# Differential attention with experts: scores of two heads at once in the row halves of TensorE

**Profiler page.** How to read it: one execution, slowest core, us unless ns; L and a number is a source line. 1 busy time by engine, 2 the same in 40 slices (tenths; PEclk the granted TensorE clock), 3 DMA queues, 4 the chain that set the end, 5 groups by cost and what they waited for, 6 DMA issues and landing times.

```text
span 742.2 us, 18185 instructions
## 1 busy us (share of the span) xinstructions
PE 679.7 (92%) x5378; PEld 490.8 (66%) x5411; DVE 408.6 (55%) x874; ACT 348.3 (47%) x830; POOL 347.0 (47%) x554
## 2 busy tenths in 40 slices
PE   0999579999999999999986899999999999999991
PEld 0555345555555555555533799999999999999990
DVE  5676888888888888888847522332223322233210
ACT  0332257766666666666673142333333433334330
POOL 9343045555555555555566324344443444444421
PEclk9999889999999999999998999999999999999997
DMA  5469622313132313232117611212212122121124
GB/s 174 159 220 314 197 80 61 100 58 100 58 100 58 100 58 96 63 88 70 56 41 255 231 28 30 35 28 42 35 29 35 28 42 35 28 35 28 35 24 127
DMA packets 55997, 62.79 MB, mean 85 GB/s; under 512 B 7191, under 2 KB 48247, under 8 KB 55942
## 3 DMA queue, kind: packets, MB, share of 16 engines
q1 hardware_dynamic: 40662, 41.33, 17.5%
q0 software_dynamic: 8704, 10.37, 8.7%
q10 hardware_dynamic: 6608, 10.81, 4.7%
HBM read 39.84 MB, written 24.33 MB: 86 GB/s over the span
## 4 chain that ended last, share of the span: by engine, by line
PE 84%; DVE 7%; DMA 3%; issue 2%; ACT 2%; SPq 1%; POOL 0%; DVEq 0%; ACTq 0%; POOLq 0%
PE bank L1332 28%; PE bank L1224 11%; PE bank L1167 11%; PE bank L1355 10%; PE bank L1211 9%; PE bank L1169 4%; PE bank L1181 3%; PE bank L1234 2%; PE bank L1311 2%; PE bank L1243 1%; DVE mx L911 1%; PE bank L1325 1%; PE bank L1353 1%; DMA sums<-d_all,idx 1%; DVE big L882 1%
## 5 line engine op out<-in xcount | busy, mean ns | idle before, releaser
L911 DVE TENSOR_REDUCE mx<-bank 128x1 f32<-128x384 f32 (+3 forms) x352 | 207.7, 636 | 42.8 <-PE bank L1169 41.3
L805 ACT ACTIVATE shared<-bank 128x512 f32<-128x512 f32 (+1 forms) x352 | 180.2, 553 | 86.0 <-PE bank L1211 48.5
L840 ACT ACTIVATE d_all<-bank,b12T 128x128 f32<-128x128 f32 x312 | 89.1, 369 | 151.0 <-PE bank L1332 151.0
L1332 PE MATMUL bank<-d_all,x_all 128*128 128x128 f32 x1248 | 145.7, 275 | 0.1
L1332 PEld LDWEIGHTS bank<-d_all,x_all 128*128 128x128 f32 x1248 | 142.4, 192 | 0.4 <-ACT d_all L840 0.4
L1167 PE MATMUL bank<-shared,big 125*128 125x384 bf16 (+3 forms) x512 | 129.1, 303 | 9.9 <-DVE mx L911 8.1
L626 POOL TENSOR_SCALAR_AFFINE_SELECT shared<-shared 128x512 f32<-128x512 f32 x128 | 80.8, 639 | 93.7 <-ACT shared L805 92.7
L1111 DVE COPY d_all<-bank 128x256 f32<-128x256 f32 x39 | 16.6, 425 | 174.5 <-PE bank L1325 174.5
L1211 PE MATMUL bank<-big,shared 128*128 128x256 bf16 (+3 forms) x480 | 110.3, 297 | 1.4 <-ACT shared L805 0.9
L1169 PE MATMUL bank<-causal,identb 128*128 128x128 bf16 x512 | 98.7, 221 | 0.0
L1167 PEld LDWEIGHTS bank<-shared,big 125*128 125x128 bf16 x512 | 49.4, 98 | 70.3 <-DVE mx L911 60.5
(11 more groups left out here) (161 smaller groups left out, 683.7 us busy)
## 6 DMA issues: line engine op xcount, KB each, us to landing
big<-in_L_ffn_W ACTq DMA_DIRECT2D x16, 512.0 KB, 3.7
big<-q_stack SPq DMA_DIRECT2D x64, 96.0 KB, 2.2
shared<-k_stack SPq DMA_DIRECT2D x64, 96.0 KB, 2.2
shared<-in_L_ffn_W SPq DMA_DIRECT2D x8, 512.0 KB, 8.1
q_stack<-big SPq DMA_DIRECT2D x8, 384.0 KB, 3.1
k_stack<-big SPq DMA_DIRECT2D x8, 384.0 KB, 3.3
x_all<-in_L_attn_x SPq DMA_DIRECT2D x4, 512.0 KB, 9.1
q_stack<-big SPq DMA_DIRECT2D x8, 256.0 KB, 3.2
```

Of the source, the lines that this page charges most:

```text
L805: act.activation(pt[kb][:, h0:h0 + heads, :], src, ACT.Exp, scale=SCALE).then_inc(exp_done, 2 if last and n == M_AT - 1 else 1)
L840: ins = act.activation(hT[layer][:, q, c, :], bank[2 * layer + q][:, c * P:(c + 1) * P], ACT.Gelu, bias=b12T[:, bass.ds((layer * NE + e) * ...
L911: dve.tensor_reduce(mx[:, r % 2, h0:h0 + heads, t], src, X, ALU.max).then_inc(s_read, 2 if first and n == O_AT - 1 else 1)
L1332: mm = pe.matmul(o[:, c * P:(c + 1) * P], w[:, k * H + c * P:k * H + (c + 1) * P], rows[:, k, :], start=(k == 0), stop=(k == chunks - 1))
```

**Starting point.**

| what | value |
|---|---|
| three runs | 742.48, 743.71, 743.81 us; median 743.71 us |
| span of the profiled execution | 742.2 us |
| PE, DVE, ACT, POOL busy in the span | 92%, 55%, 47%, 47% |
| chain that ended last, PE / DVE / DMA | 84% / 7% / 3% |
| 120 to 280 us (attention): PE, DVE, ACT, POOL busy | 159.08, 132.79, 111.15, 89.28 of 160 us |
| granted TensorE clock, 120 to 280 us | 1.00 |

**Computes.**

```python
# B, T, D = 4, 512, 256; 16 heads; 8 experts, 2 of them for each token
xn = layernorm(x)
q1, k1, q2, k2, v = split(xn @ Wqkv)            # q, k: 8 wide, v: 16 wide
A1 = causal_softmax(q1 @ k1.T / sqrt(8)) @ v    # per batch and head
A2 = causal_softmax(q2 @ k2.T / sqrt(8)) @ v
attn = rmsnorm(A1 - lam * A2) * c @ Wproj
ffn = sum over the two chosen experts of weight * W3(gelu(W2 gelu(W1 xn)))
out = x + attn + ffn
```

**Patch.** A head keeps its 48 rows (51 with the maxima) in one half of TensorE's rows, so that two heads stand in the two halves and no rows are zeros. A product of scores is two matmuls of 64 rows or fewer, one in each half, that write two banks. The causal mask is added by four matmuls of 64 rows instead of two of 128. The A scores use two slots of two banks each, and one reduction takes the maxima of both banks: 6 instead of 11 for a unit. The B products come in 6 pairs for 12 exponentials, two pairs ahead of the unit's own step. One bank holds V's results in place of two. The turned maxima and the turned result share one A slot, at the X of the new ORDER. The maxima go into q by two DMAs. The fills of the rings with zeros are gone. All sizes of the data stay.

```diff
-        ORDER = "AABABABmBABoBBAAVABVAABABVBV"
-        OUT_AT = 3
-        B_AHEAD = 3
-        assert ORDER.count("A") == ORDER.count("B") == NG
...
-        A_BANKS, B_BANKS = (bank[0], bank[1], bank[7]), (bank[2], bank[3], bank[5])
-        V_BANKS = (bank[4], bank[6])
-        NS = NG + 1
-        O_AT = ORDER[:ORDER.index("o")].count("A")
-        M_AT = ORDER[:ORDER.index("m")].count("B") + B_AHEAD
...
+        A_GROUPS = [(t, j, n, P * (t + 1)) for t, pieces in enumerate((((0, 2),), ((0, 2),), ((0, 1), (1, 1)),
+                                                                       ((0, 1), (1, 1)))) for j, n in pieces]
+        B_GROUPS = [(kb, s, j, n, T - P * kb) for kb, pieces in enumerate((((0, 1), (1, 1)), ((0, 1), (1, 1)),
+                                                                           ((0, 2),), ((0, 2),)))
+                    for j, n in pieces for s in range(2)]
+        NA, NB = len(A_GROUPS), len(B_GROUPS)
...
+        ORDER = "ABAXvBABAvBABvvAB"
+        B_AHEAD = 4
+        assert ORDER.count("A") == NA and ORDER.count("B") == NB // 2
+
+
+        A_BANKS = (banks[:, 0:1024], banks[:, 6 * 512:8 * 512])
+        B_BANKS = (bank[2], bank[3], bank[5])
+        V_BANK = bank[4]
+        NS = NA + 1
+        X_AT = ORDER[:ORDER.index("X")].count("A")
...
+        def a_slot(r, n):
+            return A_BANKS[(NS * r + n) % 2]
...
             def load(i, r):
 
-                if not (isinstance(i, int) and 4 * i + r < 3):
-                    sp.wait_ge(exp_done, NS * (4 * i + r - 2) + 3)
+                if not (isinstance(i, int) and 4 * i + r < 4):
+                    sp.wait_ge(exp_done, NB * (4 * i + r - 3) + 3)
...
                 for s in range(2):
-                    rows = slice(STACK * s, STACK * (s + 1))
-                    sp.dma_start(q_ring[rows, r, 2 * s:2 * s + 2, :], heads(q_stack, s)
+                    rows = slice(HALF * s, HALF * s + STACK)
+                    sp.dma_start(q_ring[rows, r, :, :], heads(q_stack, s)
                                  ).then_inc(unit_in[r], 16)
                     sp.dma_start(k_ring[rows, r, :, :], heads(k_stack, s)).then_inc(unit_in[r], 16)
...
             def put_max(i, r):
 
-                sp.wait_ge(exp_done, NS * (4 * i + r) + M_AT + 1 + 3)
-                sp.dma_start(q_ring[MAX_AT:P, r, :, :], mT[:, r % 2, :]).then_inc(max_rows[r], 16)
+                sp.wait_ge(mT_ready, 4 * i + r + 1)
+                for s in range(2):
+                    sp.dma_start(q_ring[HALF * s + STACK:HALF * s + DEPTH, r, :, :], mT[6 * s:6 * s + 6, r % 2, :]
+                                 ).then_inc(max_rows[r], 16)
...
-            pool.memset(q_ring[:, :, :, :], 0.0).then_inc(rings_set, 1)
-            pool.memset(k_ring[:, :, :, :], 0.0).then_inc(rings_set, 1)
...
             pool.wait_ge(consts, CONSTS)
-            pool.wait_ge(rings_set, 2)
-            for r in range(4):
-                pool.dma_start(k_ring[MAX_AT:P, r, :, :], minus1[0:3, :].rearrange("p (j n) -> p j n", j=2)
-                               ).then_inc(minus_in, 16)
+            for s in range(2):
+                for r in range(4):
+                    pool.dma_start(k_ring[HALF * s + STACK:HALF * s + DEPTH, r, :, :],
+                                   minus1[0:3, :].rearrange("p (j n) -> p j n", j=2)).then_inc(minus_in, 16)
...
             def copy_mT(i, r):
-                act.wait_ge(st_ps, NS * (4 * i + r) + M_AT + 1)
-                act.activation(mT[:, r % 2, :], B_BANKS[M_AT % 3][0:12, 0:T // 2].bitcast(BF16), ACT.Copy
-                               ).then_inc(exp_done, 1)
+                act.wait_ge(mT_ps, 4 * i + r + 1)
+                act.activation(mT[:, r % 2, :], a_slot(r + 1, X_AT)[0:12, 512:512 + T // 2].bitcast(BF16), ACT.Copy
+                               ).then_inc(mT_ready, 1)
...
             def copy_outT(i, r):
 
                 act.wait_ge(pv_done, KB * (4 * i + r) + KB)
-                act.activation(outT[:, (r + 1) % 2, :], V_BANKS[(r + 1) % 2][:, :], ACT.Copy).then_inc(outT_ready, 1)
+                act.activation(outT[:, (r + 1) % 2, :], V_BANK[:, :], ACT.Copy).then_inc(outT_ready, 1)
...
+            def exps(i, r, g):
+
+                kb, s, j, heads, w = B_GROUPS[g]
+                act.wait_ge(st_ps, NB * (4 * i + r) + g + 1)
+                if g == 0 or B_GROUPS[g - 1][0] != kb:
+
+                    act.wait_ge(pv_done, KB * (4 * i + r) + kb + 1)
+                src = B_BANKS[g % 3][:, 0:w * heads].rearrange("p (h n) -> p h n", h=heads)
+                h0 = 2 * s + j
+                act.activation(pt[kb][:, h0:h0 + heads, :], src, ACT.Exp, scale=SCALE).then_inc(exp_done, 1)
...
             def step(i, r, tail):
                 last = tail and r == 3
-                for g, (kb, h0, heads, w) in enumerate(B_GROUPS):
-                    n = b_place(g)
-                    if n == M_AT + 1 and not last:
+                load_weights(i, r)
+                copy_outT(i, r)
+                for g in range(B_AHEAD, NB + B_AHEAD):
+                    if g == B_AHEAD + 2 and not last:
                         copy_mT(i + (r + 1) // 4, (r + 1) % 4)
-                    if g == OUT_AT:
-                        load_weights(i, r)
-                        copy_outT(i, r)
-                    act.wait_ge(st_ps, NS * (4 * i + r + 1) + n + 1)
-                    if g == 0 or B_GROUPS[g - 1][0] != kb:
-
-                        act.wait_ge(pv_done, KB * (4 * i + r) + kb + 1)
-                    src = B_BANKS[n % 3][:, 0:w * heads].rearrange("p (h n) -> p h n", h=heads)
-                    act.activation(pt[kb][:, h0:h0 + heads, :], src, ACT.Exp, scale=SCALE
-                                   ).then_inc(exp_done, 2 if last and n == M_AT - 1 else 1)
+                    if g < NB:
+                        exps(i, r, g)
+                    elif not last:
+                        exps(i + (r + 1) // 4, (r + 1) % 4, g - NB)
...
             def maxima(i, r, g, first=False):
-                t, h0, heads, w = A_GROUPS[g]
+                t, j, heads, w = A_GROUPS[g]
                 n = a_place(g)
                 dve.wait_ge(s_ps, NS * (4 * i + r) + n + 1)
-                src = A_BANKS[n % 3][:, 0:w * heads].rearrange("p (h n) -> p h n", h=heads)
-                dve.tensor_reduce(mx[:, r % 2, h0:h0 + heads, t], src, X, ALU.max
-                                  ).then_inc(s_read, 2 if first and n == O_AT - 1 else 1)
+                src = a_slot(r, n).rearrange("p (s n) -> p s n", s=2)[:, :, 0:heads * w]
+                src = src.rearrange("p s (j n) -> p s j n", j=heads)
+                to = mx[:, r % 2].rearrange("p (s j) t -> p s j t", s=2)[:, :, j:j + heads, t]
+                dve.tensor_reduce(to, src, X, ALU.max).then_inc(s_read, 2 if first and n == X_AT - 1 else 1)
...
             def normalize(i, r, alone=False):
 
-                dve.wait_ge(s_ps, NS * (4 * i + r + 2) + (NS if alone else O_AT + 1))
+                dve.wait_ge(s_ps, NS * (4 * i + r + 2) + (NS if alone else X_AT + 1))
+                rows_of_bank = a_slot(r + 2, X_AT)[:, 0:512].rearrange("p (g e) -> p g e", e=32)
                 dve.reciprocal(rsum[:, r % 2, :], rows_of_bank[:, :, VD]).then_inc(at_step, 1)
                 rs = rsum[:, r % 2, :].unsqueeze(2).to_broadcast([P, 4 * KB, VD])
...
             def scores(i, r, g, first=False):
 
-                t, h0, heads, w = A_GROUPS[g]
+                t, j0, heads, w = A_GROUPS[g]
                 if g == 0:
                     pe.wait_ge(unit_in[r], 16 * 4 * (i + 1))
                 n = a_place(g)
                 pe.wait_ge(s_read, NS * (4 * i + r) + n + 1)
+                if n == X_AT + 2 and not first:
+                    pe.wait_ge(mT_ready, 4 * i + r)
+                slot = a_slot(r, n)
                 for c in range(heads):
-                    o = A_BANKS[n % 3][:, c * w:(c + 1) * w]
-                    pe.matmul(o, q_ring[0:MAX_AT, r, h0 + c, t * P:(t + 1) * P],
-                              k_ring[0:MAX_AT, r, (h0 + c) % 2, 0:w], start=True, stop=False)
-                    mm = pe.matmul(o[:, t * P:(t + 1) * P], identb[:, :], causal[:, :], start=False, stop=True)
-                mm.then_inc(s_ps, 2 if first and n == O_AT - 1 else 1)
+                    for s in range(2):
+                        rows = slice(HALF * s, HALF * s + STACK)
+                        at = 512 * s + c * w
+                        pe.matmul(slot[:, at:at + w], q_ring[rows, r, j0 + c, t * P:(t + 1) * P],
+                                  k_ring[rows, r, j0 + c, 0:w], start=True, stop=False)
+
+
+                    for m in range(2):
+                        for s in range(2):
+                            rows = slice(HALF * s, HALF * s + HALF)
+                            at = 512 * s + c * w + t * P
+                            mm = pe.matmul(slot[:, at:at + P], ident_halves[rows, m, :], causal_halves[rows, m, :],
+                                           start=False, stop=(m == 1))
```

(174 more changed lines are left out.)

29 lines of the change are left out of this document (14 added, 15 removed).

**Outcome.** The kernel now needs 8.0% more time.

The changed kernel takes 801.73 us (median of four runs, 801.04 to 803.03) against 743.10 us before: a ratio of 1.0797, 95% interval 1.078 to 1.0814. It is slower by 58.6 us.

What follows compares the result with a forecast made beforehand. The prediction took TensorE to bound the kernel before, and a serial chain of about 10.6 us per unit to bound the changed one. At 1.2 us over 9.41, 32 units add 38 us: forecast 780 us, between 735 and 805.

Steps and rivals of the forecast that it cites:

- the ring: Serial chain through all engines, closing once per unit: forecast about 10.6 us, 1.2 us over the present 9.41.
- TensorE streams nearly without a gap: In each 9.41 us unit of the kernel before, TensorE was taken to be the bound.
- the waits hide behind it: In the kernel before, VectorE's waits were said to be covered by TensorE's work; no size given.
- about 1 us of A columns and 1 us of B columns: TensorE's saving per unit if both row halves run at once, less if doubled mask matmuls cost their issue.
- The five starts of reductions: VectorE's saving from fewer reductions of maxima; no time was given.
- the two-bank reduction: VectorE's reduction after the last A of a step: about 1.25 us, at most twice 0.69.
- the two exponentials: Exponentials of the B pair behind the first V, needed before the second V: 0.95 us.
- splitting and turning: Splitting the maxima, with the next unit's first reduction between, and turning them: 2.77 us.
- small hand-overs: Unsized allowance for passing work between engines, included in the total of about 10.6 us per unit.
- way to a faster kernel: Both mask waits vanish under TensorE's other work; units take some 8.9 us, kernel 727 us; chance of faster 0.24.
- Thirty-two units make 38 us: Whole-kernel loss from 1.2 us more in each of the 32 units.
- The ring term: The part of the forecast loss that comes from longer units: 1.2 us each, 38 us in all.

**Why the prediction was right in direction and short in size.**

**The main cause.** The change is slower because its order of work closes a ring of serial waits once in each of the 32 units: the first product with the values, then the B scores (keys on the partitions) whose exponentials and mask the second product needs, then the second product, once more scores, exponentials and mask, the last product, the last A scores (queries on the partitions), the reduction of their maxima, its splitting into parts, and turning them. At full clock a unit, from one copy of the turned maxima to the next, takes 10.68 us with the ring and took 9.41 us before it, which is 37.5 us over the 30 whole units (282.8 us before, in which the first unit took 10.28). With the same work in another order, which takes the first product and the first scores, exponentials and mask out of the ring, the kernel took 747.3 us in place of 801.7.

**What bounded the kernel before.** The prediction said that TensorE streams nearly without a gap and that the waits hide behind it. That held: it was busy 9.36 of 9.41 us in a unit.

**What the change saves.** The prediction had TensorE save about 1 us of A columns and 1 us of B columns in a unit, less if the doubled mask matmuls cost their issue. TensorE's busy time fell from 9.36 to 7.94 us at full clock, 1.4 us, while its instructions rose from 89 to 105. The two halves run at once: two matmuls of 384 columns took 0.34 us together in the changed kernel (at 301.75 in the timeline above), and one alone 0.33 us before:

```profile
L1211 PE MATMUL bank<-big,shared 128*128 128x384 bf16 x94 | 30.5, 326 | 0.0
```

(Count | busy us, mean ns | idle before.) The Trainium skill ("TensorE: Matmul & The Clock Gate", Part 3: Packing small matmuls — row/col tiling) says that matmuls in different row groups run concurrently; the trace agrees, by those two numbers. The saving was real and worth nothing in this order, for TensorE was no longer the bound. The five starts of reductions that VectorE saves made its reductions 7.5 us shorter in the whole kernel (207.7 to 200.2 us), but its busy time in a unit did not fall (7.75 us before, 7.90 after, means of 30 units).

**The ring.** The prediction added it up from the durations of the kernel before to about 10.6 us; measured 10.68. Its links came out near their sizes: the two-bank reduction 1.23 us (1.25 foreseen), the first product 1.06 us (1.0), the two exponentials 0.87 us (0.95), the mask 0.64 us (0.64). That the sum fits so well is in part luck: splitting and turning took 2.44 us, from the start of the split to the copy, where 2.77 were foreseen, and the two pairs of B matmuls, 0.32 and 0.27 us of the chain, had no term but the "small hand-overs". The split itself became dearer: its four small operations take 1.28 us in a unit on average, 0.98 us before. Of the 112 of them between 112 and 420 us, the 37 that overlap a mask on GpSimd took 0.50 us on average and the other 75 took 0.23 us; before, none ran beside a mask. That the mask is the cause is not tested. Two cuts show that the ring binds: 0.54 us off the last reduction of maxima made the unit 0.66 us shorter (771.1 us), and the same 0.54 us off the reduction before it changed nothing (800.8 us).

**The other side.** The prediction's way to a faster kernel was that the waits for masks vanish under other work, at 8.9 us a unit. They did not: TensorE's matmuls stood 0.51 us for the mask before the second product, and 1.37 us for the parts, and the mask before the last product still stands in the chain.

**The step that fell short: the sum took TensorE's clock as unchanged.** "Thirty-two units make 38 us" has one price for a unit, that at full clock. The ring term was right (37.5 us), but 12 of 30 units ran at a granted clock of 0.66 to 0.90 and took 11.95 us on average, 15.2 us more. One of them, the first, follows a wait of 6.25 us ahead of the loop and makes 2.5 of these; the other eleven follow the ring's own waits. The stretch behind the last whole unit, at a clock of 0.64, took another 5.9 us, in which the trace does not tell the ring's part from the clock's. That is why 801.7 us came and not 780. The clock falls right behind a wait: in one such unit it was 1.00 up to the wait of 1.25 us for the parts and in the first microsecond after it, and 0.50 in the two microseconds that followed, where the first product took 1.9 us instead of 1.06:

```profile
320.05:321.30 1.25, 0.02 (x2) 0.00 (x0) 1.22 (x5) 1.24 (x3) 0.21 (x1) 1.00 0.63 112
321.30:322.30 1.00, 0.96 (x12) 0.68 (x16) 1.00 (x1) 0.54 (x1) 0.00 (x0) 1.00 0.97 365
322.30:324.30 2.00, 2.00 (x11) 0.28 (x12) 0.79 (x3) 0.05 (x1) 0.00 (x0) 0.50 0.04 13
```

(Start:end in us, length, busy us of PE, weight load, DVE, ACT and POOL, granted clock, DMA share, GB/s, in the kernel after; a clock of 0.50 is the lower level, 1.2 of 2.4 GHz.) With that wait filled by useless matmuls, 28 of 30 units kept the full clock, the 30 units took 322.4 us instead of 335.6, and the kernel 793.7 us. Slow products sit on the ring, so most of a lower clock is paid: the eleven units were busy 1.5 us longer on TensorE than those at full clock (9.42 against 7.94 us) and took 1.2 us longer. The Trainium skill ("TensorE: Matmul & The Clock Gate", A second HAM failure mode: psum-queue depth-cycling) tells of a kernel whose clock went back and forth because of short waits between groups of matmuls; here it did so in eleven units with no wait of TensorE's matmuls over 1.4 us. Why some units fall and others with the same wait do not stays open: the unit that follows the wait of 1.37 us at 310.64 ran at 1.00.

**Left over.** In the other order a full-clock unit takes 9.20 us, 0.2 us less than before the change, and the 30 units 280.9 us against 282.8, five at a lower clock included. Yet the kernel is still 0.65% slower than before it. In the traces the loss lies outside the 30 units: 4.1 us ahead of them, where the first turn now comes behind the first product (1.94 us there, at the lower clock) and its mask, and 1.7 us behind them. In that order the masks wait for GpSimd's other work in part of the units, so the next bound looks to be there and not in TensorE; no run tests that.

**What to carry to other kernels.**

When the engine that bounds a pipelined loop gets faster, first add up the longest chain that leads from one step to the same place in the next, through every engine in program order; if it is longer than the shortened work, the gain turns into waits, and the order must change with the work. To learn whether an operation is on that ring, cut the same amount from it and from its neighbour: here one gave 0.66 us per unit and the other nothing. And give TensorE's new waits a price of their own in the sum, because its clock may fall behind them.

**What the runs showed of the hardware.**

The granted clock fell in a loop in which TensorE's matmuls waited no more than 1.4 us at a time: eleven units of 30 ran at 0.81 to 0.90 behind such waits. Filling 1.2 us of waiting per unit raised it to 1.00 in the middle of the loop; so did a ring shorter by 0.66 us (29 of 30 units at full clock), with nothing filled. Two matmuls of 384 columns in the two row halves took 0.34 us together, where one alone took 0.33 us. A reduction of two banks (1024 elements in each partition) took 1.23 us where one of 512 takes 0.69 us. VectorE's small operations on 16 elements in each partition took 0.50 us on average where they overlapped a mask on GpSimd, and 0.23 us otherwise.
